# Two chained attention layers: layer two's queries normalised with tokens on the partitions, with waits and loads moved

## The diff under test

Layer two's q tile is now computed with tokens on the partitions (four matmuls with the tokens as weights, as the v tile), and DVE adds the bias while taking it from an MX bank into QN; before, ACT took it from an ST bank. POOL squares QN, adds the eight squares of each head in three halving additions, takes the power and multiplies QN by it; the norm tile n of PE and ACT's copy of it are gone. PE turns QN by transposes, and DVE takes the turned tile with the embedding and the scale in one operation, which POOL did before. The k tiles and the last r tile lie a step earlier. Further: the first half of the values of step 1 comes after the third score of the step, in pairs that begin a new accumulator; three matmuls whose result is not used stand before the first maxima; the fill of WL stands earlier on DVE; ACT's part of the first batch's gates is a step earlier; at the end the loads of ON are issued by POOL, beside those of DEN on SP, with semaphores of their own; and the second of the last z tiles stands before the last values.

```diff
     W_COLS[_name] = (_at, _at + _n)
     _at += _n
 W_WIDTH = _at
-COLS = ["bq1", "bk1", "bq2", "bk2", "qe", "temp"]
+COLS = ["bq1", "bk1", "bk2", "qe", "temp"]
 R_COLS = {}
 _at = 0
-for _name, _n in (("bv1", D), ("bo1", D), ("bv2", D), ("bp", D), ("brs", NG + 2)):
+for _name, _n in (("bv1", D), ("bo1", D), ("bv2", D), ("bp", D), ("brs", NG + 2), ("bq2", D)):
     R_COLS[_name] = (_at, _at + _n)
     _at += _n
 R_WIDTH = _at
...
     for b in range(B):
         p = PAIRS * (b + 1) + 1
         for s, kind, n in ((3, "y", 0), (4, "y", 1), (9, "t", 0), (10, "t", 1), (11, "q", 0), (12, "q", 1),
-                           (14, "n", 0), (16, "k", 0), (17, "k", 1), (19, "v", 0), (20, "v", 1),
-                           (22, "r", 0), (26, "r", 1)):
+                           (15, "k", 0), (17, "k", 1), (19, "v", 0), (20, "v", 1),
+                           (22, "r", 0), (25, "r", 1)):
             put((p + s // TILES, s % TILES), kind, b if kind == "y" else B + b, n)
     for n, s in enumerate((5, 6, 7)):
         put((ALL_PAIRS - 2, s), "z", 0, n)
...
     return (1 + (s + AHEAD) // TILES, (s + AHEAD) % TILES)
 
 
-GATES_AT = (ALL_PAIRS - 1, 1)
-ACT_KINDS, DVE_KINDS = ("t", "q", "n", "k"), ("v", "y", "r", "z")
+GATES_AT = (ALL_PAIRS - 1, 0)
+ACT_KINDS, DVE_KINDS = ("t", "k"), ("v", "y", "q", "r", "z")
 SCORE_BANKS = 3
 ST_USE, MX_USE = {}, {}
...
             for p in range(ALL_PAIRS - 3, ALL_PAIRS):
                 pair(p)
 
-            sp.wait_ge(on_ready, SEGMENTS - 1)
-            for u in range(2):
-                sp.wait_ge(e_store[u], stores_ahead(UNITS - 1 + (u != (UNITS - 1) % 2)))
-            heads = slice(H * (SEGMENTS - 1), H * SEGMENTS - 2)
+            all_stored(sp)
             for qh in range(2):
-                here = slice(qh * HALF, (qh + 1) * HALF)
-                sp.dma_start(DEN[0:LAST, here], os_[heads, qh, DH:VROW, :].to_broadcast([H - 2, DH, HALF]))\
-                  .then_inc(last_loaded[qh], 16)
-                sp.dma_start(ON[0:LAST, here], os_[heads, qh, 0:DH, :]).then_inc(last_loaded[qh], 16)
+                sp.dma_start(DEN[0:LAST, qh * HALF:(qh + 1) * HALF],
+                             os_[LAST_HEADS, qh, DH:VROW, :].to_broadcast([H - 2, DH, HALF])).then_inc(last_den[qh], 16)
             for b in range(B):
                 for n in range(2):
                     sp.wait_ge(out_ready, 2 * b + n + 1)
...
                 if kh == 1:
                     done.then_inc(mx_ready, 1)
 
-            def keep_clock():
-
-                nc.tensor.matmul(PV[:, :], w["k1"], W[:, W_COLS["k1"][0]:W_COLS["k1"][0] + HALF], start=True, stop=True)
+            def keep_clock(to):
+
+                nc.tensor.matmul(to, w["k1"], W[:, W_COLS["k1"][0]:W_COLS["k1"][0] + HALF], start=True, stop=True)
 
             def turn_maxima(pm):
...
                     dve_taken(pe, "v", p // PAIRS, 1)
                 for s in range(TILES):
                     ahead, qt = due(p, s)
+                    first_values = 2 if s == 1 and p > 0 and starts_unit(p) else 1
                     for at, j in enumerate(score_order(p, s)):
                         if turn_at(p, s, j):
                             turn_maxima(p + 1)
                         scores(p, s, j)
                         if p + ahead < ALL_PAIRS:
                             maxima(p + ahead, qt, j // 2, j % 2)
-                        if at % 2 == 1:
-                            values_before(p, s, at // 2)
+                        if at in (first_values, 3):
+                            values_before(p, s, at // 3)
                     for kind, g, n in extra_at(p, s):
                         extra(kind, g, n)
...
                     for t in range(4):
                         k = 4 * n + t
                         last = nc.tensor.matmul(to[:, t * 128:(t + 1) * 128], XNT[:, k * 128:(k + 1) * 128],
-                                                w[f"v{layer}"], start=True, stop=True)
-                elif kind == "n":
-
-                    pe.wait_ge(sq_ready, 2 * (g - B) + 2)
-                    for t in range(TILES):
-                        last = nc.tensor.matmul(to[:, t * H:(t + 1) * H], SQ[:, t * 128:(t + 1) * 128], w["heads"],
-                                                start=True, stop=True)
+                                                w[f"{kind}{layer}"], start=True, stop=True)
                 elif kind == "r":
 
                     pe.wait_ge(rn_ready, 2 * (g - B) + n + 1)
                     for t in range(4):
                         k = 4 * n + t
-                        last = nc.tensor.matmul(to[:, t * 128:(t + 1) * 128], RH[:, k * D:(k + 1) * D], w["ident"],
-                                                start=True, stop=True)
+                        last = nc.tensor.transpose(to[:, t * 128:(t + 1) * 128], QN[:, k * D:(k + 1) * D], w["ident"])
                 elif kind == "y":
 
                     pe.wait_ge(on_ready, g + 1)
...
             pe.wait_ge(scaled, 2)
             for kind, g, n in FIRST[:8]:
                 tile(kind, g, n, first_bank[kind, g, n]).then_inc(first_full, 1)
+            for _ in range(3):
+                keep_clock(ST[:, 1, :])
             for qt in range(TILES):
                 for hh, kh in ((0, 0), (0, 1), (1, 0), (1, 1)):
                     maxima(0, qt, hh, kh)
...
                 for hh, kh in ((0, 0), (0, 1), (1, 0), (1, 1)):
                     maxima(1, qt, hh, kh)
                 if qt + 1 < AHEAD:
-                    keep_clock()
+                    keep_clock(PV[:, :])
             for p in range(ALL_PAIRS):
                 pair(p)
             pe.wait_ge(mx_taken, len(MX_USE))
-            tile("z", 1, 0, last_bank[0]).then_inc(z_ready, 1)
+            for n in (0, 1):
+                tile("z", 1, n, last_bank[n]).then_inc(z_ready, 1)
             for part in range(2):
                 values(ALL_PAIRS - 1, TILES - 1, part)
-            for n in (1, 2):
-                tile("z", 1, n, last_bank[n]).then_inc(z_ready, 1)
+            tile("z", 1, 2, last_bank[2]).then_inc(z_ready, 1)
 
             pe.wait_ge(wl_loaded, 64)
             pe.wait_ge(wl_sums, 1)
...
                 act.wait_ge(st_ready, use + 1)
                 if kind == "t":
                     last = nc.scalar.copy(XNT[:, here], src)
-                elif kind == "q":
-                    if n == 0:
-                        act.wait_ge(q_third, g)
-                    last = nc.scalar.activation(QT[:, here], src, ACT.Identity, bias=col["bq2"])
-                elif kind == "n":
-                    wait(act, rn_ready, 2 * (g - B))
-                    last = nc.scalar.copy(N2[:, :], src[:, 0:TILES * H])
                 else:
                     act.wait_ge(k_third, g)
                     last = nc.scalar.activation(KT[:, here], src, ACT.Identity, bias=col["bk2"])
...
                     dve.wait_ge(biased, g + 1)
                     Xh = X[:, g, 4 * n:4 * n + 4, :].rearrange("p t c -> p (t c)")
                     last = nc.vector.tensor_tensor(Xh, src, Xh, ALU.add)
+                elif kind == "q":
+                    last = nc.vector.tensor_tensor(QN[:, here].rearrange("p (t c) -> p t c", t=4),
+                                                   src.rearrange("p (t c) -> p t c", t=4),
+                                                   row["bq2"].unsqueeze(1).to_broadcast([128, 4, D]), ALU.add)
                 elif kind == "r":
-                    act_taken(dve, "q", g, n)
-                    last = nc.vector.tensor_tensor(QT[:, here], src, QT[:, here], ALU.mult)
+                    dve.wait_ge(q_third, g)
+                    dve.wait_ge(small_ready, 4)
+                    last = nc.vector.tensor_scalar(QT[:, here], src, col["qe"], head_scale[:, :], ALU.add, ALU.mult)
                 else:
                     last = take_z(n, src)
                 last.then_inc(mx_taken, 1)
...
                                         ALU.mult, ALU.add).then_inc(xn_dve, 1)
             norm(1)
             nc.vector.memset(STQ[:].bitcast(F32), 0.0).then_inc(fill_ready, 1)
+            nc.vector.memset(WL[:, :, 0:2 * OUTW], 0.0).then_inc(wl_zero, 1)
+            nc.vector.tensor_copy(WL[:, :, 2 * OUTW:], w["sums"].rearrange("p (a h) -> p a h", a=2)).then_inc(wl_sums, 1)
             for kind, g, n in FIRST[2:6]:
                 first_extra(kind, g, n, first_bank[kind, g, n])
             dve.wait_ge(ones_ready, 2)
...
                 kind, g, n = FIRST[full]
                 dve.wait_ge(first_full, full + 1)
                 first_extra(kind, g, n, first_bank[kind, g, n])
-            nc.vector.memset(WL[:, :, 0:2 * OUTW], 0.0).then_inc(wl_zero, 1)
-            nc.vector.tensor_copy(WL[:, :, 2 * OUTW:], w["sums"].rearrange("p (a h) -> p a h", a=2)).then_inc(wl_sums, 1)
             for qt in range(TILES):
                 maximum(0, qt)
             split_first()
...
             for half in range(2):
                 here = slice(half * HALF, (half + 1) * HALF)
```

(83 more changed lines are left out.)

## The program it belongs to

```python
def block(x):                                    # x: (2, 1024, 128)
    x = x + attention(layernorm(x))              # layer one: q, k, v, softmax, Wo
    return x + moe_attention(layernorm(x))       # layer two

def moe_attention(x):
    q, k, v = heads(Wq, bq), heads(Wk, bk), heads(Wv, bv)       # (2, 16, 1024, 8)
    q_norm = q / jnp.linalg.norm(q, axis=-1, keepdims=True)
    q_scaled = (q_norm + query_embedding[None]) * jax.nn.softplus(temperature)[None]
    attn = jnp.einsum('bhqd,bhkd->bhqk', q_scaled, k) / math.sqrt(hd)
    h = softmax(attn) @ v
    ...                                          # gates over the heads: softmax, top 3
    return (h * masked_gates.sum(-1, keepdims=True)) @ Wp.T + bp
```

## Where the time went without the edit

| | before |
|---|---|
| median of three runs (lowest to highest) | 695.13 us (694.31 to 697.44) |
| the profiled execution: its own time, and its span | 695.71 us, 693.8 us |
| busy: PE, DVE, ACT, POOL | 651.7, 649.2, 598.7, 214.7 us |
| chain of work that ended last | PE 70%, DVE 14%, ACT 5%, POOL 4%, DMA 3%, issue 3% |
| PE idle before L543 until ACT's copy L706 ended | 6.1 us in 14 waits |
| mean granted clock of TensorE | 0.986 of full speed |

### One profiled run, no edit

How to read it: one execution, slowest core, us unless ns; L and a number is a source line. 1 busy time by engine, 2 the same in 40 slices (tenths; PEclk the granted TensorE clock), 3 DMA queues, 4 the chain that set the end, 5 groups by cost and what they waited for, 6 DMA issues and landing times.

```text
span 693.8 us, 15998 instructions
## 1 busy us (share of the span) xinstructions
PE 651.7 (94%) x6452; PEld 189.8 (27%) x6452; DVE 649.2 (94%) x734; ACT 598.7 (86%) x1132; POOL 214.7 (31%) x256
## 2 busy tenths in 40 slices
PE   4689999999999999999999999999999999999993
PEld 2222222222222323322222323322222222222332
DVE  6999999999999987999999997899999999999577
ACT  3548999999999787889999878799999999999880
POOL 5476100011113168882112246894012311111100
PEclk9799999999999999999999999999999999999997
DMA  3515010101013000133002110033102210100020
GB/s 111 195 37 203 24 34 25 34 25 34 24 33 93 14 20 25 34 113 110 25 21 67 55 34 24 1 124 115 34 24 67 60 33 26 33 26 6 7 89 31
DMA packets 19758, 36.21 MB, mean 52 GB/s; under 512 B 6216, under 2 KB 6248, under 8 KB 19684
## 3 DMA queue, kind: packets, MB, share of 16 engines
q1 hardware_dynamic: 13716, 21.98, 10.1%
q0 software_dynamic: 5968, 13.21, 5.7%
HBM read 18.60 MB, written 16.11 MB: 50 GB/s over the span
## 4 chain that ended last, share of the span: by engine, by line
PE 70%; DVE 14%; ACT 5%; POOL 4%; DMA 3%; issue 3%; SPq 1%; DVEq 0%; POOLq 0%; ACTq 0%
PE PV L543 32%; PE ST L528 29%; DVE NM L817 9%; ACT PT L692 4%; PE MX L491 2%; DMA STQ<-NB 1%; PE ST L596 1%; ACT E L706 1%; DVE RDEN L1024 1%; PE ST L590 1%; PE MX L596 1%; POOL RN L1133 1%; DVE stats L899 1%; PE MX L624 1%; DVE WL L997 1%
## 5 line engine op out<-in xcount | busy, mean ns | idle before, releaser
L817 DVE TENSOR_REDUCE NM<-MX 128x1 f32<-128x1024 f32 x512 | 585.2, 1216 | 18.4 <-PE MX L491 17.5
L692 ACT ACTIVATE PT<-ST 128x512 f32<-128x512 f32 x1024 | 554.5, 596 | 41.8 <-PE ST L528 27.2
L543 PE MATMUL PV<-PT,VA 128*32 128x256 f32 x4096 | 327.0, 391 | 6.7 <-ACT E L706 6.1
L491 PE MATMUL MX<-STK,STQ 62*128 62x512 bf16 x1024 | 309.5, 384 | 10.6 <-DVE NM L817 5.5
L528 PE MATMUL ST<-STQ,STK 64*128 64x512 bf16 x1024 | 308.5, 382 | 1.6 <-DMA STQ<-NB 1.0
L543 PEld LDWEIGHTS PV<-PT,VA 128*32 128x32 f32 x4096 | 81.2, 108 | 213.2 <-issue 111.7
L528 PEld LDWEIGHTS ST<-STQ,STK 64*128 64x128 bf16 x1024 | 62.9, 93 | 205.0 <-ACT PT L692 174.5
L1068 POOL TENSOR_SCALAR NB<-TM 16x128 bf16<-16x128 f32 x31 | 9.0, 292 | 314.2 <-ACT TM L713 309.9
L491 PEld LDWEIGHTS MX<-STK,STQ 62*128 62x128 bf16 x1024 | 59.8, 94 | 25.7 <-DVE NM L817 19.5
L1133 POOL TENSOR_TENSOR RN<-N,half_neg 128x32 f32<-128x32 f32 x8 | 43.6, 5451 | 6.3 <-ACT N L729 6.1
L348 POOL DMA_DIRECT2D STQ<-NB x62 | 34.7, 560 | 9.1 <-POOL NB L1070 9.1
(11 more groups left out here) (134 smaller groups left out, 276.9 us busy)
## 6 DMA issues: line engine op xcount, KB each, us to landing
STQ<-q_parts SPq DMA_DIRECT2D x62, 96.0 KB
STK<-k_parts SPq DMA_DIRECT2D x62, 96.0 KB
q_parts<-QB POOLq DMA_DIRECT2D x9, 256.0 KB, 2.9
q_parts<-QB POOLq DMA_DIRECT2D x3, 768.0 KB, 4.8
k_parts<-KB POOLq DMA_DIRECT2D x9, 256.0 KB, 2.9
k_parts<-KB POOLq DMA_DIRECT2D x3, 768.0 KB, 5.1
head_sums<-E SPq DMA_DIRECT2D x124, 18.0 KB
ON<-head_sums POOLq DMA_DIRECT2D x6, 256.0 KB, 3.6
```

What stands on the lines that cost most here:

```text
L491: done = nc.tensor.matmul(MX[:, use % 2, here], STQ[rows, pm % BUFS, qt * 128:(qt + 1) * 128], STK[rows, pm % BUFS, here], start=True, sto ...
L543: last = nc.tensor.matmul(PV[32 * g:32 * g + 32, cols], VA[:, p // PAIRS % 2, v:v + 32], PT[:, s % 2, j, cols], start=(s == 0 and part == ...
L692: nc.scalar.activation(PT[:, s % 2, j, :], st_bank(use), ACT.Exp).then_inc(st_taken, 1)
L817: nc.vector.tensor_reduce(NM[:, pm % 2, c:c + 1], MX[:, use % 2, :], AX.X, ALU.max, negate=True)\
```

## Expected

PE was taken to set the pace in the extra-tile stretches, with PE and DVE nearly full elsewhere; 695.1 - 3.7 - 1.6 - 2.5 - 2.4 = 684.9, put at 686 us because some would meet DVE, range 681 to 691.5.

## Measured

Faster: a run takes 0.6% less time than it did.

The changed kernel takes 692.3 us (median of 11 runs, 689.14 to 693.68) against 696.29 us of the kernel before, timed beside it: a ratio of 0.994, 95% interval 0.9927 to 0.9954. It is faster by 0.6%, about 4.0 us, which is clear of the noise; about 9 us had been forecast (686 against 695.13 us). The profiled execution took 691.75 us, span 690.0 us.

The account below looks back on a forecast made before the run.

Parts of the forecast that it names:

- The norms leave PE: In the two stretches with extra tiles, 16 small matmuls (1.96 us, less about 0.1 overlap, twice) leave PE: -3.7 us.
- The queries turned by transposes: In the extra-tile stretches, 1.16 us becomes about 0.66, four times; DVE's 0.69 us take limits, 0.4 each: -1.6 us.
- The queries taken by DVE, and POOL's longer chain: Q tile eviction, about 0.7 us four times, fits DVE's idle time; POOL's chain grows but starts earlier: 0.
- The first values of a step moved behind one more score and maximum, 14 times: Values that waited for the copied accumulator (0.42 us) come about 0.22 us later; 14 of these give -2.5 us.
- The start: At the kernel's start, the WL copy leaving DVE's path and a warmer clock together give -2.4 us.
- 0.9 from WL: At the start the 4.46 us copy leaves DVE's path; first maxima wait for a load until 24.21 us: 0.9 gained.
- 1.5 from a warmer clock: At the kernel's start, a warmer clock may give 1.5 us more.
- The end: One load lands about 0.9 us earlier, but the last values stand behind a z tile waiting for the division: 0.

## Afterwards

### Why the prediction was right for the extra tiles and wrong in its sum

In this part a mark is ACT's copy of the turned row maxima, which comes once for each of the 32 pairs but the first, at the same step.

The main cause of the measured gain is the work that left PE in the two stretches with extra tiles, where PE sets the pace. The main cause of the shortfall is that two other gains of the forecast, of 2.5 and 2.4 us, did not come: the first turned into a loss of 1.6 us between the first and the last mark, and of the second 0.9 us came, which a second fall of the clock, 2.1 us, covered in the profiled execution.

- **The norms leave PE: forecast -3.7 us. Right.** The stretch between two marks with the norm tile takes 22.41 us instead of 24.30, in both batches, 3.78 us in all. The kernel before with one matmul of 128 columns in place of its eight norm matmuls of 16 columns was 3.0 us faster (692.29 against 695.28), and in its trace these two stretches are 2.95 us shorter.
- **The queries turned by transposes: forecast -1.6 us. Right.** Four transposes take 0.66 us where the matmuls took 1.16. With the matmuls put back into the changed kernel, the stretch with both tiles takes 20.80 instead of 20.13 us in each batch, 1.35 us in all. The forecast counted 0.4 of each 0.5 us, because DVE's take of the tile would limit the step; 0.34 is left of each. That reason fits the rows: DVE waits about 0.4 us for a tile turned by matmuls and not at all for one turned by transposes.
- **The queries taken by DVE, and POOL's longer chain: forecast 0. Right.** From the mark before the q tiles to the one behind them it is 24.04 us after and 24.08 before. The additions on POOL take 0.73, 0.40 and 0.30 us for each half and delay one row shift by some two microseconds. PE does not wait for its load in the profiled execution; with five unused matmuls ahead of the first maxima instead of three, and with the queries turned by matmuls, it waited 0.7 and 1.0 us there in the second batch, so this term is not free in every execution.
- **The first values of a step moved behind one more score and maximum, 14 times: forecast -2.5 us. Wrong, also in sign.** The step that failed is that PE's wait for the copy of the accumulator counts as time of the kernel, so that shortening it by 0.22 us gains as much each time. (14 times 0.22 us would also be 3.1 us and not 2.5.) What the runs showed in its place is a loss of about 0.12 us at a copy. Outside the stretches with extra tiles PE and DVE run nearly level, and the order of PE's queue couples them through two banks of maxima. PE's wait for the copy went down from 6.1 us to 0.2 us, but the maximum that was moved ahead of the values finds its bank still in DVE's hands: its weight load waits 0.31 us, and that holds up the values and the next maximum, for which DVE then waits 0.27 us. A copy costs 0.44 us instead of 0.33. With the values alone put back the changed kernel takes 690.4 us instead of 692.3; against the kernel before, timed beside each, that is 1.0 us, and between the first and the last mark of the traces it is 1.6 us (577.41 against 579.00), some 0.12 us at a copy outside the extra tiles and 0.15 at two copies among them. In the busy times both engines read 99% in the loop (132.5 and 133.3 of 134 us from 66 us on, before); which of two nearly full engines can take a delay was visible only in what each wait was followed by.
- **The start: forecast -2.4 us, of which 0.9 from WL and 1.5 from a warmer clock. The 0.9 us came, but only half of it from WL; the clock gave the other half and no more.** DVE's copy into WL, a small tile of weights for the end, now stands where POOL is idle and takes 0.10 us instead of 4.46; DVE begins its maxima 0.62 us after PE's first instead of 1.49. Without the three unused matmuls ahead of the first maxima it is 1.05 us: 0.44 us come from WL, and 0.43 from PE's first maxima, which with these matmuls run at the granted clock 1.00 instead of 0.50 (0.61 us instead of 1.04). Of the 1.5 us from the clock no run shows more than these 0.43: from DVE's first maximum to the first mark the kernel before needs 40.30 us, the changed kernel without the three matmuls 40.19 us, and with them, in an execution with a single fall of the clock, 40.23 us. What the forecast left out is that the granted clock can fall a second time, at 52 to 56 us: in the changed kernel's profiled execution it did, and the same stretch took 42.40 us, 2.1 us more. In the seven traces it takes 40.2 to 40.3 us where the clock fell once and 42.1 to 42.4 us where it fell twice. Second falls were seen with and without each part that was tried. The mean clocks of the runs of the kernel before fall into two groups, 0.981 to 0.982 and 0.986 to 0.987, which would fit such a fall in some of them. Those of the changed kernel do so too: nine runs at 0.982 to 0.984 took 691.75 to 693.68 us, two at 0.989 and 0.990 took 690.49 and 689.14 us. Without the three matmuls two runs of six were at 0.981. So the matmuls may make a second fall more frequent, and it may hide part of the gain in the median. That is not shown: one execution of each kernel was traced, and with five matmuls the traced one had a second fall at a mean clock of 0.988.
- **The end: forecast 0. Right.** Behind the last mark both take 44.25 us. The first reciprocal of the last divisors begins 2.7 us earlier against the mark, but the last exponentials of ACT end at the same place, 671.2 us after and 675.1 before with marks 3.8 us apart, and the last values and tiles come behind them. The copy of the last accumulator begins 0.7 us later against the mark, since the last values stand behind one more tile, as the forecast had it.

The norms and the turns, 3.8 and 1.35 us, make 5.1 us; with the values put back the kernel is indeed 0.74% (5.1 us) faster than before, so the 0.9 us of the start do not show in the medians. The moved values take 1.0 to 1.9 us away, 1.6 by the traces. What is left, 3.2 to 4.1 us, lies within the interval of the measured gain (3.2 to 5.1 us around 4.0).

### What to carry to other kernels

Read what a wait is worth from the engine that the wait hands over to: if the next wait behind it is for another nearly full engine, removing the first only shows the second, and moving work ahead of it in the same queue can lengthen the chain. Work taken from the engine that sets the pace counts nearly in full, but only in the stretch where it does, and only until another engine sets the pace there: of the norms' 1.96 us 1.89 counted, of a turn's 0.50 us 0.34; lay two traces side by side by a mark that comes once per round, and each part of a change of several parts can be read by itself. Where the clock can fall at the start, look at more than one execution before its cost is put down to a change.

### What the runs showed of the hardware

- A copy of 128x4 elements on DVE, from 21.33 to 25.79 us, took 4.46 us while POOL ran two operations of 128x1024 elements from 21.54 to 25.76 us, and 0.10 us at a place where POOL was idle. The Trainium skill, GPSIMD Engine Reference, section 1, Specifications, says that POOL's interfaces to SBUF are shared with DVE, and that they contend with DVE's instructions in a mode with two ports or with two SBUF inputs. The two durations agree with that, but no run here separates the mode.
- The clock of TensorE fell from 2.4 to 1.2 GHz (granted 1.00 to 0.50) at the start of each of the seven traces. Without unused matmuls ahead of the first maxima PE was idle from 18.8 to 19.5 us on until 23.5 to 24.2 us, and the clock fell in that pause, at 21.5 to 23.0 us. With three it fell behind the pause that was left, at 24.3 to 25.2 us, while PE did the first maxima with waits between them, and with five at 28.5 us, though PE had been busy without a pause until 23.2 us. It came back 6.8 to 13.6 us later. The Trainium skill, TensorE: Matmul & The Clock Gate, section "What's actually happening", says that the number of slow matmuls at a kernel's start differs from run to run of the same kernel. The mean clock of the changed kernel's eleven runs, 0.982 to 0.990, differs likewise; the second fall was in three of seven traces, but no kernel was traced twice.
- Four transposes of 128x128 f32 took 0.66 us, four f32 matmuls with the identity 1.16 us. A single instruction of each shows the same 0.27 us, but the trace has four instructions for the transposes and eight for the matmuls (x4 and x8 in the rows). The Trainium skill, TensorE: Matmul & The Clock Gate, section "Part 4: PE-mode transpose", gives about 275 ns for one bf16 transpose inside a kernel; the f32 ones here agree with that figure (272 ns in the median), and the time of four had to be read from the group.
